# Moving six of 32 scan steps of a two-layer block into its attention stage

## The diff under test

The first 26 steps of a batch's scan (`EARLY`) stay in M, one or two in each of the 16 expert rounds (`steps`). The last six, all of the second half of the tokens, run in T: two beside the first pair of second passes, four beside the second pair; in the last T they stand between the feed-forward tiles. They use one PSUM bank for the decay, in turn for the two groups, one for C, and borrowed SBUF tiles. `finish(1)`, which closes the second half, follows them in T. The output projection of that half is taken out of `down` and made at the end of T (`late_down`, added by `late_result`); the attention's output projection goes to banks 0 and 1 instead of 6 and 7. The result is now summed in place in `x1`, and the stage no longer waits for its store, save in the last T.

The core of the diff (the `load_b`, store and `add` parts, the bodies of the helpers that only move, and the code that ran the last T are left out):

```diff
--- before.py
+++ after.py
@@ -228,6 +228,41 @@
             return bank((5, 7)[g])
...
+        def late_output(n_, g):
+            return sres[:, g, 0:HALF] if n_ % 2 == 0 else hcT[:, g, :]
+        def late_b(b0, t):
+            k = t - EARLY
+            if b0 is None:
+                return att[:, k // 2, (k % 2) * HALF:(k % 2 + 1) * HALF]
+            if k < 2:
+                return att[:, 2, k * HALF:(k + 1) * HALF]
+            return hb[:, :, :].rearrange("p i d -> p (i d)")[:, (k - 2) * HALF:(k - 1) * HALF]
+        def late_banks(b0):
+            return (bank(6), bank(7)) if b0 is not None else (bank(0), bank(1))
+        def steps(e):
+            return range(e * EARLY // (2 * EXPERTS), (e + 1) * EARLY // (2 * EXPERTS))
...
-                if b0 is not None:
+                def both(step, t):
+                    for g in range(2):
+                        step(b0, b1, t, g)
+                both(make, EARLY)
+                if b0 is not None:
+                    pool.wait_ge(S["xqT_p"], nth("xqT_p", b1 * TILES + TILES - 1))
+                    both(make, EARLY + 1)
                     for k in range(4):
                         over(k)
-                    for k in range(4):
+                    both(add, EARLY)
+                    back(0)
+                    back(1)
+                    both(add, EARLY + 1)
+                    back(2)
+                    back(3)
+                    both(make, EARLY + 2)
+                    both(make, EARLY + 3)
+                    for t in range(EARLY + 2, 2 * NST):
+                        for g in range(2):
+                            add(b0, b1, t, g)
+                            if t + 2 < 2 * NST:
+                                make(b0, b1, t + 2, g)
+                else:
+                    both(make, EARLY + 1)
+                    over(0)
+                    both(make, EARLY + 2)
+                    for k in range(3):
+                        over(k + 1)
                         back(k)
-                else:
-                    over(0)
-                    for k in range(4):
-                        if k < 3:
-                            over(k + 1)
-                        back(k)
+                        both(make, EARLY + 3 + k)
+                    back(3)
...
@@ -734,12 +800,23 @@
                     act.wait_ge(S["pv_p"], nth("pv_p", w - 2))
                     act.activation(pt[par][:, :, :, :], bank(2 * par, 2), ACT.Exp, scale=float(DH) ** -0.5).then_inc(S["p_r"], 1)
+                def late_decay(t, g):
+                    if b1 is None:
+                        return
+                    n_ = t % NST
+                    w = (b1 * 2 + 1) * NST + n_
+                    act.wait_ge(S["h_s"], nth("h_s", 2 * w + g - 1))
+                    act.activation(late_banks(b0)[0], delta[:, g, HALF:N], ACT.Exp, scale=A_s[:, g, n_:n_ + 1]).then_inc(S["dA_r"], 1)
...
+                after = {(0, 1): (0, 1), (0, 5): (1, 0), (1, 0): (1, 1),
+                         (2, 0): (2, 1), (2, 2): (3, 0), (2, 4): (3, 1), (2, 6): (4, 0),
+                         (3, 0): (4, 1), (3, 2): (5, 0), (3, 4): (5, 1)}
                 def second_pass(s):
                     if b0 is None:
                         return
@@ -765,14 +847,26 @@
                         probs(s, i, i % 2)
                         if i == 0 and s % 2 == 0:
                             minus_max(s + 1)
+                        if (s, i) in after:
+                            k, g = after[s, i]
+                            late_decay(EARLY + k, g)
                         if i == 5:
...
@@ -1055,17 +1152,31 @@
                     pe.wait_ge(S["hqT_r"], nth("hqT_r", f))
                     pe.wait_ge(S["res_r"], nth("res_r", f - 2))
                     o = bank(6 + i % 2)[:, 0:P]
-                    for g in range(2):
-                        pe.matmul(o, u[:, g, i * P:(i + 1) * P], wo2_s[:, g, :], start=(g == 0), stop=False)
+                    early = i < TILES // 2
+                    if early:
+                        for g in range(2):
+                            pe.matmul(o, u[:, g, i * P:(i + 1) * P], wo2_s[:, g, :], start=(g == 0), stop=False)
                     for c, (f0, m) in enumerate(CH):
-                        t = pe.matmul(o, hqT[i % 2][0:m, c, :], wdT[0:m, c, :], start=False, stop=(c == 2))
+                        t = pe.matmul(o, hqT[i % 2][0:m, c, :], wdT[0:m, c, :], start=(c == 0 and not early), stop=(c == 2))
                     t.then_inc(S["dn_p"], 1)
+                def late_down():
+                    pe.wait_ge(S["yg_r"], nth("yg_r", b1 * 4 + 3))
+                    pe.wait_ge(S["res_r"], nth("res_r", b1 * TILES + TILES - 2))
+                    for i in range(TILES // 2, TILES):
+                        for g in range(2):
+                            t = pe.matmul(bank(6)[:, (i % 4) * P:(i % 4 + 1) * P], u[:, g, i * P:(i + 1) * P], wo2_s[:, g, :],
+                                          start=(g == 0), stop=(g == 1))
+                    t.then_inc(S["ld_p"], 1)
...
@@ -1135,8 +1250,11 @@
                     if b1 is not None and s == 2:
                         pe.wait_ge(S["hqT_r"], nth("hqT_r", b1 * TILES + TILES - 1))
                         pe.wait_ge(S["res_r"], nth("res_r", b1 * TILES + TILES - 1))
+                    late = {(0, 0): 0, (1, 0): 1, (2, 0): 2, (2, 4): 3, (3, 0): 4, (3, 4): 5}
                     scores_k(0)
                     for i in range(TILES):
+                        if b1 is not None and (s, i) in late:
+                            spread_c(b1, EARLY + late[s, i], late_banks(b0)[1])
...
@@ -1163,9 +1286,11 @@
                         pe.wait_ge(S["att_r"], nth("att_r", (b0 + 1) * 2 * SETS - 2 + h))
                         for i in range(4 * h, 4 * h + 4):
                             for s in range(SETS):
-                                t = pe.matmul(bank(6 + h)[:, (i % 4) * P:(i % 4 + 1) * P], att[:, s, i * P:(i + 1) * P], wout_s[:, s, :],
+                                t = pe.matmul(bank(h)[:, (i % 4) * P:(i % 4 + 1) * P], att[:, s, i * P:(i + 1) * P], wout_s[:, s, :],
                                               start=(s == 0), stop=(s == SETS - 1))
                         t.then_inc(S["wo_p"], 1)
+                        if h == 0 and b1 is not None:
+                            late_down()
             sections(pe, M, T, C)
...
@@ -1325,6 +1450,17 @@
                     dve.wait_ge(S["du_r"], b1 * 2 + 2)
                     assert n1[0] == N_LINK1, n1
+            def finish(b0, b1, tb):
+                w = b1 * 2 + tb
+                dve.wait_ge(S["y_r"], nth("y_r", 2 * (w + 1) * (NST - 1) - 1))
+                for g in range(2):
+                    uh = u[:, g, tb * HALF:(tb + 1) * HALF]
+                    dve.scalar_tensor_tensor(out=uh, in0=uh, scalar=D_s[:, g:g + 1], in1=sum_of(tb, g) if b0 is not None else bank(2 * tb + g),
+                                             op0=ALU.mult, op1=ALU.add).then_inc(S["yy_r"], 1)
+                    dve.wait_ge(S["yy_r"], nth("yy_r", w * 2 + g))
+                    dve.tensor_tensor(uh, uh, sres[:, g, tb * HALF:(tb + 1) * HALF], ALU.mult).then_inc(S["yg_r"], 1)
...
-                        continue
-                    scan(2 * e, 0)
+                if b0 is None:
+                    for t in range(EARLY):
+                        for g in range(2):
+                            scan(t, g)
+                            times_c(t, g)
+                        if t == NST + 1:
+                            finish(b0, b1, 0)
+                for e in range(2 * EXPERTS if b0 is not None else 0):
+                    ts = steps(e) if b1 is not None else ()
+                    if len(ts) > 0:
+                        scan(ts[0], 0)
                     if e >= 2:
                         gather(e - 2)
-                    scan(2 * e, 1)
-                    times_c(2 * e, 0)
+                    if len(ts) > 0:
+                        scan(ts[0], 1)
+                        if len(ts) > 1:
+                            times_c(ts[0], 0)
                     times_g(3 * e)
-                    times_c(2 * e, 1)
+                    if len(ts) > 0:
+                        times_c(ts[0], 1 if len(ts) > 1 else 0)
                     times_g(3 * e + 1)
-                    scan(2 * e + 1, 0)
-                    scan(2 * e + 1, 1)
-                    times_c(2 * e + 1, 0)
+                    if len(ts) > 1:
+                        scan(ts[1], 0)
+                        scan(ts[1], 1)
+                        times_c(ts[1], 0)
+                    elif len(ts) > 0:
+                        times_c(ts[0], 1)
                     times_g(3 * e + 2)
-                    times_c(2 * e + 1, 1)
-                    if e == EXPERTS:
-                        finish(0)
+                    if len(ts) > 1:
+                        times_c(ts[1], 1)
+                    if b1 is not None and NST + 1 in ts:
...
-                finish(1)
```

(152 more changed lines are left out.)

192 lines of the change are left out of this document (87 added, 105 removed).

## The program it belongs to

```python
xn = layernorm(x)
x = x + attention(xn, Wqkv, bqkv, Wout, bout) + experts(xn, wqkv, w1, w2)
xn = layernorm(x)
x = x + scan_block(xn, ...) + fp4_ffn(xn, w_gate, w_up, w_down)

def scan_block(x):                       # 16 states n, 256 channels d
    ...
    dA  = exp(delta[..., None] * A)      # [b, t, d, n]
    dBu = delta[..., None] * u[..., None] * Bm[:, :, None, :]
    h_t = dA_t * h + dBu_t               # along t
    y_t = sum_n h_t[d, n] * C_t[n]
    y = y + u * D
    return y * silu(res) @ W_out

def fp4_ffn(x):
    h = silu(fp4_linear(x, w_gate)) * fp4_linear(x, w_up)
    return fp4_linear(h, w_down)
```

## Where the time went without the edit

| | before |
|---|---|
| median of 3 runs | 1628.65 us |
| the runs | 1635.51, 1628.65, 1623.82 us |
| span of the profiled execution | 1630.7 us |
| busy share, TensorE / VectorE / ScalarE / GpSimd | 82% / 73% / 47% / 39% |
| mean granted TensorE clock | 0.936 of full speed |
| DMA, mean over the span | 44 GB/s |

### Profiler output for the unedited kernel

How to read it: one execution, slowest core, us unless ns; L and a number is a source line. 1 busy time by engine, 2 the same in 40 slices (tenths; PEclk the granted TensorE clock), 3 DMA queues, 4 the chain that set the end, 5 groups by cost and what they waited for, 6 DMA issues and landing times.

```text
span 1630.7 us, 26268 instructions
## 1 busy us (share of the span) xinstructions
PE 1337.5 (82%) x8786; PEld 831.9 (51%) x8790; DVE 1182.9 (73%) x1993; ACT 763.1 (47%) x1160; POOL 640.3 (39%) x524
## 2 busy tenths in 40 slices
PE   4799987988988888988988788978988888855566
PEld 3366665734544667634444567634444677522224
DVE  5344446558999875659999775559999865559986
ACT  4322141467767153567765143567755244254321
POOL 4000000008989140018989040018989040036634
PEclk9799998999999999989999899999999999979997
DMA  6200012014111020023110021023110030012200
GB/s 174 83 15 1 14 27 38 2 41 130 58 46 33 15 56 22 14 67 104 53 52 21 17 44 33 2 75 108 52 47 26 3 57 21 1 60 71 65 13 13
DMA packets 54753, 72.27 MB, mean 44 GB/s; under 512 B 8292, under 2 KB 25596, under 8 KB 54564
## 3 DMA queue, kind: packets, MB, share of 16 engines
q1 hardware_dynamic: 49456, 68.40, 15.5%
q10 hardware_dynamic: 5156, 2.12, 0.5%
HBM read 61.36 MB, written 9.04 MB: 43 GB/s over the span
## 4 chain that ended last, share of the span: by engine, by line
PE 46%; DVE 22%; issue 13%; POOL 6%; ACT 6%; DMA 3%; SPq 2%; DVEq 1%; POOLq 0%; ACTq 0%; PEldq 0%
PE ps L954 7%; PE ps L967 5%; DVE xn L1365 4%; DVE hc L1377 4%; PE ps L848 4%; PE ps L1111 3%; POOL y L466 3%; DVE negmax L1429 3%; DVE x_in L1365 3%; PE ps L1127 3%; PE ps L1113 3%; DMA ks<-parts_d 3%; PE ps L1025 2%; PE ps L1026 2%; PE ps L989 2%
## 5 line engine op out<-in xcount | busy, mean ns | idle before, releaser
L476 POOL TENSOR_TENSOR dBu<-du,bs 128x512 f32<-128x512 f32 x256 | 326.5, 1280 | 252.4 <-DMA bs<-b_d 214.3
L954 PE MATMUL ps<-xnT,w1T 128*128 128x512 f32 (+1 forms) x768 | 383.3, 618 | 34.9 <-ACT sa L692 15.5
L700 ACT ACTIVATE ps<-delta,A_s 128x512 f32<-128x512 f32 x256 | 175.1, 689 | 177.8 <-DVE x_in L1365 118.1
L967 PEld LDWEIGHTS ps<-w2T,hT 128*128 128x128 f32 (+1 forms) x1536 | 200.7, 203 | 111.5 <-issue 65.9
L967 PE MATMUL ps<-w2T,hT 128*128 128x128 f32 (+1 forms) x1536 | 209.6, 290 | 36.6 <-DVE x L1350 35.0
L466 POOL TENSOR_TENSOR y<-y,hc 128x512 f32<-128x512 f32 x168 | 214.1, 1276 | 17.4 <-DVE hc L1377 16.8
L954 PEld LDWEIGHTS ps<-xnT,w1T 128*128 128x128 f32 (+1 forms) x768 | 130.2, 187 | 156.3 <-issue 113.0
L449 POOL COPY x<-x 128x1024 f32<-128x1024 f32 x4 | 4.2, 1038 | 480.9 <-DVEq L190 480.9
L1339 DVE TENSOR_TENSOR hT<-sa,ps 128x512 f32<-128x512 f32 (+1 forms) x192 | 130.5, 680 | 80.5 <-PE ps L954 58.7
L735 ACT ACTIVATE pt<-ps 128x1024 f32<-128x1024 f32 x128 | 130.1, 1023 | 114.0 <-PE ps L1113 114.0
L1429 DVE TENSOR_REDUCE negmax<-ps 128x4 f32<-128x1024 f32 x128 | 153.9, 1222 | 39.9 <-PE ps L1026 38.7
(11 more groups left out here) (236 smaller groups left out, 2253.2 us busy)
## 6 DMA issues: line engine op xcount, KB each, us to landing
bs<-b_d SPq DMA_DIRECT2D x128, 256.0 KB, 3.3
qs<-parts_d SPq DMA_DIRECT2D x144, 64.0 KB
ks<-parts_d SPq DMA_DIRECT2D x144, 64.0 KB
parts_d<-part SPq DMA_DIRECT2D x8, 768.0 KB, 3.6
x_in<-in_L_attn_x SPq DMA_DIRECT2D x4, 512.0 KB, 4.5
st<-in_L_ffn_w SPq DMA_DIRECT2D x16, 128.0 KB, 6.3
out<-res SPq DMA_DIRECT2D x4, 512.0 KB, 3.3
st<-in_L_ffn_w SPq DMA_DIRECT2D x8, 176.0 KB, 6.9
```

Of the source, the lines that this page charges most:

```text
L476: pool.tensor_tensor(dBu[g][n_ % 2][:, :], du[:, g, tb * HALF:(tb + 1) * HALF], bs[n_ % RING][:, :], ALU.mult)\
L700: act.activation(decay_bank(g), delta[:, g, tb * HALF:(tb + 1) * HALF], ACT.Exp, scale=A_s[:, g, n_:n_ + 1]).then_inc(S["dA_r"], 1)
L954: pe.matmul(bank((2, 6)[k % 2] if gate else k % 2)[0:m, :], w1T[:, k // 3, gate * F + f0:gate * F + f0 + m], xnT[:, BAND + tb * HALF:BAND ...
L967: t = pe.matmul(bank(3)[:, s * P:(s + 1) * P], hT[e % 2][0:m, c, s * P:(s + 1) * P], w2T[0:m, e, c, :], start=(c == 0), stop=(c == 2))
```

## Expected

The prediction took the scan to bound M, with VectorE and GpSimd close together; -48 us for three M, +30 for three T and -7 for the last M and T gave -25, so 1604 us, between 1576 and 1636.

## Measured

Faster: a run takes 1.6% less time than it did.

The kernel after takes 1601.57 us (median of 4 runs, 1596.48 to 1603.59) against 1626.24 us (4 runs, 1622.05 to 1635.51): the ratio is 0.9841, with a 95% interval of 0.9802 to 0.9879. The forecast was 1604 us.

A forecast was written before the change was run, and what follows sets the result against it.

The forecast's parts named there:

- VectorE bounds M, with GpSimd close behind: In an M with both batches: VectorE busy 163.69 of 174 us, GpSimd 154.25, TensorE 149.28; the scan sets the time.
- M would lose 16 us: Each of three M with both batches: 14 us from shorter rounds, the rest from the closing leaving; 48 us in all.
- a round with one step run at TensorE's pace: In M: a one-step round takes about 8.1 us against 10.9 with two steps; six of 16 shorten by about 2.4 us.
- T would pay 10 us: Each of three T behind an M with both batches grows by 10 us, 30 us in all.
- the four steps of the second pair of passes about fill VectorE's gaps: In T's second pair of second passes: four steps, 15.1 us, and the closing about fill all of VectorE's gaps.
- the last M and T would gain 7 us: At the kernel's end: 23 us leave the last M, the last T grows by 15 to 18, gaining about 7.
- the growth of the last T: Last T, VectorE busy 37.08 of 59 us: grows by 15 to 18 us, its work coming to 63 us.
- The single decay bank: In T: ScalarE and VectorE alternate, each T grows 25 us, M loses only 9, about 1670 us; chance of slower 0.13.
- The direction: Whole kernel: faster by over 1%, chance 0.62; within 1%, 0.25; slower, 0.13.
- -48, +30 and -7 us: Changes forecast for the three M with both batches, the three T behind them, and the last M and T; sum -25 us.

## Review

### Why the prediction was right, and where its terms were off

**The main cause.** Before, the scan's work held M back on VectorE: it passed through the rounds of the experts, 9.92 us in the second half, without a gap, while it idled for 38.6 of the 130.4 us of the following T. The change takes six of 32 steps out of each M (177.8 to 165.9 us in the first, 37.7 us over three) and puts them into that idle time (T 130.4 to 134.2 us, 6.6 over three). With all steps put back into M, and every other part of the change kept, the kernel took 1633.54 us against 1631.17 for the one before, and M 178.7 us: the move alone makes the gain.

**That VectorE bounds M, with GpSimd close behind, was right, and closer than the prediction used.** With GpSimd's sums cut to 8 of 512 columns M did not fall (180.9 us in the first), with VectorE's products cut so it fell by 6 us, to 171.9, and with both by 13, to 164.5. So three limits stand within a tenth of each other in a round: VectorE's work at 9.92 us, GpSimd's eight operations of 1.23 us at 9.84, and a loop of waits between TensorE, ScalarE and VectorE at 9.17, the round with both cuts. That is why whole steps had to leave: a step takes work off VectorE, GpSimd and ScalarE at once, and the same 12 us are not had by relieving the busiest engine alone, even by more (26 us of work) than the change takes off it (22).

**That M would lose 16 us was too much: it lost 12 to 13.** The prediction let a round with one step run at TensorE's pace and one with two at VectorE's, 14 us over the stage, and added 2 for the closing of the half at the end. The mechanism of the rounds was right: in the kernel after, TensorE is busy 16.87 of the 17.59 us of a round with one step and the next with two, and VectorE works without a gap through the 9.67 us of a two-step round behind another one. But such a pair took 19.4 to 19.8 us before, not twice the 10.9 that the prediction got from 174 us over 16 rounds, which counts the ends of M in. Up to the fourteenth of the 16 sums over the experts the first M gained 12.4 us. Behind it two things made up the rest. The end, from which the closing went, became 0.9 us shorter and not 2: before, the closing ran while TensorE was still at the last `down`, and VectorE now waits 4.7 us there for TensorE instead of 2.4. And in the last round but one the granted clock fell to 0.50 (1.2 GHz) for 3.4 us, which took 1.4 us back: with the late steps cut to 8 columns in T and M unchanged it did not fall there, and that round took 8.72 us instead of 10.12. In all, VectorE's waits for the `up` products went from 3.4 to 12.8 us, and of the 22.2 us of work removed 10.3 became idle time.

**That T would pay 10 us was much too high: it paid about 2.** With the late steps cut to 8 of 512 columns the T became only 3.2, 1.1 and 3.3 us shorter, though VectorE lost 17.7 us of work in the first. The prediction reckoned that the four steps of the second pair of passes about fill VectorE's gaps, and that TensorE, in order, would wait. It hardly did: its idle time in the first T went from 14.4 to 16.9 us. VectorE in the kernel after, in that pair:

```profile
632.04 1.28 DVE L1606 TENSOR_TENSOR_SCAN xn<-ps,carry,xq 128x512 f32<-128x512 f32 x1
633.79 0.71 DVE L1673 STREAM_TRANSPOSE turned<-att 128x512 f32<-128x512 f32 x1 [0.47 <-ACT att L836]
...
650.18 0.69 DVE L1677 TENSOR_TENSOR att<-att,turned 128x512 f32<-128x512 f32 x1
650.79 0.74 DVE L1459 SCALAR_TENSOR_TENSOR u<-u,D_s,du 128x512 f32<-128x512 f32 x1
```

The gap before the share of the attention, 8.65 us before the change, is 0.47 us, and the closing follows without a gap: the place is full, and it fits. From VectorE's last maxima of the first passes to the next stage it took 37.4 us before and 40.5 after. With the steps back in M and the split output projection kept it was 39.2, so the projection costs 1.8 us, as the chain below shows, and four steps with the closing only 1.3. The other parts of a T differ by more between stages with the same instructions (24.8 to 29.3 us for the second pair of first passes), so no price is read from them.

```profile
651.56 3.77 PE ps L1289 x32
655.33 1.79 PE ps L1169 x16
657.11 3.59 PE ps L1289 x32
```

Between the two parts of the attention's output projection stands the new `late_down`, so TensorE's work, and one sum of VectorE behind it, ends the stage, as before.

**That the last M and T would gain 7 us was wrong: they lost 2 to 3.** They took 184.4 us before, 183.4 with the steps put back, and 186.5 after. The step that failed is the growth of the last T. The prediction let it grow by 15 to 18 us, less than the work that comes in, because VectorE is busy only 37.08 of 59 us there (29.7 of 50.7 by the edges used here). It grew by 29.3 us (50.7 to 80.0) for 25.4 us of work, while the last M lost 27.2. VectorE's idle time in the two went from 30.7 to 32.7 us: the steps filled no gap. What VectorE waited for in the last T, before and then after:

```profile
DVE res L1458 <- PE ps L1061: 8.4, 6, 2.2
```

```profile
DVE xn L1606 <- POOL delta L519: 5.2, 1, 5.2
DVE xn L1606 <- ACT ps L810: 0.5, 1, 0.5
```

Before, half of these waits stood behind the last feed-forward tile, where VectorE takes up the `down` products; between the tiles it waited 4.0 us in all for TensorE. The steps stand before and between the tiles: the first one waits 5.2 us for GpSimd's product, and between the tiles VectorE still waits 4.4 us for TensorE, so the tiles come later by the steps' work. The single decay bank, which the prediction feared for every T, is not the reason: VectorE waits 0.5 us for ScalarE's decay in the whole stage. While ScalarE makes the next decay, VectorE does the product; from the chain of the kernel after, and VectorE's timeline at the same time:

```profile
1544.10 1.29 DVE xn L1606
...
1545.42 0.70 ACT ps L810
...
1546.14 1.29 DVE xn L1606
```

```profile
1545.42 0.69 DVE L1619 TENSOR_TENSOR sres<-xn,ps 128x512 f32<-128x512 f32 x1
```

**So the total was right by terms that were off both ways**: -48, +30 and -7 us were forecast, -38, +7 and +2 came. The errors of the M and the tail, 10 and 9 us, about cancelled that of the T, 23 us. The direction rests on the mechanism; that the total came so close is luck. (With the -3 us of the other stages these terms make the 32 us by which the two profiled spans differ; the medians differ by 25.)

**What is open.** What holds M now was read from one trace, as said above, TensorE in the pairs with a one-step round and VectorE, with GpSimd busy 9.58 of 9.67 us, in the other two-step rounds; no run relieved either in the kernel after. The stretches, the pair first:

```profile
384.67:402.26 17.59, 16.87 (x76) 9.82 (x76) 16.09 (x27) 13.24 (x23) 15.21 (x13) 1.00 0.18 49
402.27:411.94 9.67, 8.95 (x39) 4.80 (x39) 9.67 (x17) 7.37 (x14) 9.58 (x9) 1.00 0.15 41
```

Nor was it tried how many steps more could leave M, or whether the last six would cost less behind the tiles of the last T.

### What to carry to other kernels

When an engine passes through a stage without a gap and idles in the next, move whole units of work, and read the price in the receiving stage from the gaps of that engine's timeline, not from its busy share: here 24.5 us of work went in for 3.8. Before sizing the gain, look for the next limits of the stage that gives: with the second engine 1% and a loop of waits 8% below the first, only about half of the work that leaves comes out as time. Idle time helps only where the moved work can stand: in the last T the engine's gaps lay at the start and behind the last tile, the steps between the tiles, and they cost what they saved.

### What the runs showed of the hardware

VectorE did not mind GpSimd's sums in M: with 59 us of GpSimd's work gone its busy time was 164.85 us against 164.82. The operations of a round there read one operand from PSUM. The closing of the first half, whose operations read `u` with a second operand in SBUF, did mind it: two of its operations took 1.75 and 1.63 us at 460.86 and 462.64 us of the kernel before, beside GpSimd, and 0.74 and 0.69 us in the closing at the end of M, when GpSimd had stopped. In T the product of a share with its denominators, `att*turned`, took 0.69 us as a rule but 1.80 us at 590.64 us of the kernel after, beside a GpSimd operation that had begun 0.13 us earlier and ended at 591.89. At 1299.62 us the product began 0.02 us before the same GpSimd operation: it took 0.69 us, and GpSimd's 1.92 instead of 1.39. So the one that began later gave way; the kernel before has four cases of the first kind and two of the second. The Trainium skill, GPSIMD Engine Reference, section Specifications, says that GpSimd shares its SBUF interface with VectorE and collides with instructions that have two SBUF inputs; these observations agree.

A change of ScalarE's function table took 1.283 us, 33 times in an M, 42 us of the 115.65 that it is busy. The Trainium skill, ScalarE: Activation LUTs, section What ACT_TABLE_LOAD costs, has the same 1283 ns for the load, and a drain of some 1380 ns beside it; no such time is seen here: the load at 482.34 us, with both cuts in M, follows the activation before it by 0.02 us, and the next one starts at 483.63.
